# Cross-attention and mixture of experts: the second batch prepared inside the attention loop

**Profile.** The page is one execution under the profiler, slowest core; times in us unless marked ns, Lnnn a source line. Parts: engine busy times, 40 slices in busy tenths (PEclk is TensorE's granted clock), DMA queues, the critical chain, the costliest instruction groups (busy, mean ns, idle before and its releaser), DMA issues.

```text
span 508.5 us, 7077 instructions
## 1 busy us (share of the span) xinstructions
PE 464.0 (91%) x2540; PEld 290.0 (57%) x2540; DVE 413.1 (81%) x678; ACT 233.9 (46%) x320; POOL 147.8 (29%) x174
## 2 busy tenths in 40 slices
PE   0268889999999999999999999999999399999997
PEld 0257545655565555556555555556554255988875
DVE  5998999789879888977989798898979425678876
ACT  1556635555465555646464564546445111622000
POOL 4758750523223151322315052232505000000000
PEclk9878899999999999999999999999999699999999
DMA  8804032413422440342243144322314800000011
GB/s 196 250 21 43 1 33 72 44 30 40 98 42 25 102 43 25 39 105 42 24 104 37 27 43 103 44 24 43 31 33 42 266 3 22 23 0 1 2 41 41
DMA packets 36273, 28.00 MB, mean 55 GB/s; under 512 B 16744, under 2 KB 30064, under 8 KB 36240
## 3 DMA queue, kind: packets, MB, share of 16 engines
q0 software_dynamic: 6320, 8.53, 16.2%
q1 hardware_dynamic: 29920, 19.03, 12.8%
HBM read 17.98 MB, written 1.11 MB: 38 GB/s over the span
## 4 chain that ended last, share of the span: by engine, by line
PE 83%; DVE 9%; DMA 3%; issue 2%; ACT 2%; SPq 0%; DVEq 0%
PE psum L982 22%; PE psum L969 18%; PE psum L953 9%; PE psum L930 9%; PE psum L1109 9%; PE psum L913 4%; PE psum L1018 3%; PE psum L991 3%; PE psum L1025 2%; DVE probs L587 2%; DMA wo_sb<-in_L_xattn_Wo_dram 2%; DMA attn_T<-in_ctx_dram 1%; DVE probs L683 1%; DVE psum_acc L691 1%; DVE rs_b L570 1%
## 5 line engine op out<-in xcount | busy, mean ns | idle before, releaser
L349 POOL DMA_DIRECT2D k_rot<-k_sin x128 | 112.8, 1351 | 231.2 <-DVE k_rot L652 231.2
L466 ACT ACTIVATE probs<-psum 128x1024 f32<-128x1024 f32 x128 | 127.7, 1027 | 94.0 <-PE psum L969 93.3
L683 DVE TENSOR_SCALAR probs<-probs 128x1024 f32<-128x1024 f32 x128 | 88.3, 695 | 56.0 <-ACT probs L466 55.9
L982 PE MATMUL psum<-probs,v_sb 128*64 128x512 f32 x512 | 124.0, 605 | 0.0
L691 DVE TENSOR_TENSOR psum_acc<-psum_acc,probs 128x1024 f32<-128x1024 f32 x96 | 117.7, 1226 | 3.3
L982 PEld LDWEIGHTS psum<-probs,v_sb 128*64 128x64 f32 x512 | 31.1, 136 | 52.9 <-issue 39.9
L969 PE MATMUL psum<-q_hi,k_hi 64*128 64x512 f32 x256 | 58.0, 449 | 0.8 <-ACT probs L466 0.8
L969 PEld LDWEIGHTS psum<-q_hi,k_hi 64*128 64x128 f32 x256 | 24.2, 186 | 55.1 <-issue 49.0
L969 PE MATMUL psum<-q_lo,k_hi 64*128 64x512 f32 x256 | 50.8, 392 | 0.0
L969 PE MATMUL psum<-q_hi,k_lo 64*128 64x512 f32 x256 | 50.7, 391 | 0.0
L953 PE MATMUL psum<-wv_h,ctxT_h 128*128 128x256 f32 x128 | 39.8, 311 | 0.0
(11 more groups left out here) (139 smaller groups left out, 705.0 us busy)
## 6 DMA issues: line engine op xcount, KB each, us to landing
k_rot<-k_sin POOLq DMA_DIRECT2D x128, 64.0 KB, 3.1
rden_b<-rden_scratch SPq DMA_DIRECT2D x32, 128.0 KB, 2.9
attn_T<-in_ctx_dram SPq DMA_DIRECT2D x4, 512.0 KB, 6.8
wqk_raw<-in_L_xattn_Wq_dram SPq DMA_DIRECT2D x8, 256.0 KB, 3.2
wqk_raw<-in_L_xattn_Wkv_dram SPq DMA_DIRECT2D x8, 256.0 KB, 3.5
wv_raw<-in_L_xattn_Wkv_dram SPq DMA_DIRECT2D x8, 256.0 KB, 3.6
W_nat<-in_L_ffn_W_dram SPq DMA_DIRECT2D x1, 2048.0 KB, 12.7
x_sb<-in_x_dram SPq DMA_DIRECT2D x2, 512.0 KB, 4.6
```

What stands on the lines that cost most here:

```text
L349: pool.dma_start(k_rot[to, half, :], k_sin[of, half, :], accum_op=ALU.add).then_inc(k_swapped[half], 16)
L466: nc.scalar.activation(probs[:, c % P_SLOTS, :, :], scores[c % 2], ACT.Exp, scale=SCALE).then_inc(exp_done, 1)
L683: nc.vector.tensor_scalar(chunk(c), chunk(c), E_MIN, E_MAX, ALU.max, ALU.min).then_inc(clipped, 1)
L982: last = nc.tensor.matmul(o_ps[head_rows(h), :], v_sb[:, u // 2 % 2, j, at + h * DHEAD:at + (h + 1) * DHEAD], probs[:, c % P_SLOTS, h, :], ...
```

**Timings so far.**

- Time, median of 3 runs: 509.85 us (508.77 to 510.24)
- Time of the profiled execution: 510.5 us
- Its span: 508.5 us
- TensorE busy: 464.0 us (91%)
- VectorE busy: 413.1 us (81%)
- ScalarE busy: 233.9 us (46%)
- GpSimd busy: 147.8 us (29%)
- Mean granted TensorE clock, share of full speed: 0.973
- Chain that ended last: TensorE 83%, VectorE 9%, DMA 3% of the span

**Computes.**

```python
def layernorm(x): return (x - mean(x)) / sqrt(var(x) + 1e-5)
def attention(latents, context):
    lat = layernorm(latents) * lat_g + lat_b
    ctx = layernorm(context) * ctx_g + ctx_b
    q = heads(lat @ Wq); k, v = heads(ctx @ Wkv)
    k = rope(k, cos, sin)                     # k*cos + (halves of k swapped)*(-sin, sin)
    a = softmax(clip(q @ k.T * 64**-0.5, -11, 11))
    return merge(a @ v) @ Wo + bo
x = x + attention(layernorm(x), ctx_1024)     # x is normalised twice: here and as lat
x = x + experts(layernorm(x))                 # top 1 of 8 experts, capacity 128 rows each
```

**Modification.** Only the first batch is prepared ahead of the loop, as three blocks of 512 rows (context, x, context); the three blocks of the second batch are prepared in units 0 to 7 of the loop: statistics in units 0, 2, 4, normalisation by ScalarE in units 1, 3, 5, one transpose group in each of the units 1 to 6, its low part one unit later. VectorE instead of GpSimd takes the low parts, the first split of the weights is ScalarE's and VectorE's, and the bias is added to x by a DMA in the loop. The two normalisations of x become one, with `var*(1+EPS) + EPS*EPS` in place of `var + EPS`. Inverse roots in and behind the loop are computed on VectorE by three Newton steps from an integer guess, without ScalarE's Sqrt. cos and sin are loaded once each and spread fourfold by ScalarE. The first swap of k goes by plain DMAs into a buffer and an addition on VectorE. 24 transposes of the identity stand ahead of TensorE's first work. `attn_T` is laid out batch by batch.

```diff
+            def refine(n, to):
+                then(nc.vector.scalar_tensor_tensor(out=half_[:, :], in0=var[:, n, :], scalar=-0.5, in1=root[:, :],
+                                                    op0=ALU.mult, op1=ALU.mult))
+                then(nc.vector.tensor_tensor(step_[:, :], half_[:, :], root[:, :], ALU.mult))
+                then(nc.vector.scalar_tensor_tensor(out=to, in0=step_[:, :], scalar=1.5, in1=root[:, :],
+                                                    op0=ALU.add, op1=ALU.mult))
+            def inverse_std(n):
+                then(add_eps(n))
+                then(nc.vector.tensor_scalar(root[:, :].bitcast(INT32), var[:, n, :].bitcast(INT32), -0.5, float(ROOT_BITS),
+                                             ALU.mult, ALU.add))
+                refine(n, root[:, :])
+                refine(n, root[:, :])
+                refine(n, rstd[:, n, :])
...
+            def sum_first(half):
+                dve.wait_ge(swapped_first[half], 64)
+                dve.wait_ge(k_terms, 2 * (half + 1))
+                nc.vector.tensor_tensor(k_rot[:, half, :], k_rot[:, half, :], k_swap[:, half, :], ALU.add).then_inc(summed_first, 1)
...
 # VectorE ahead of the loop
-            x_stats(0)
-            ctx_stats(0)
-            normalise_rows(0)
-            stats_again(0)
-            normalise_x_again(0)
-            x_stats(1)
-            ctx_stats(1)
-            normalise_rows(1)
+            measure_rows(0)
+            low_qk_weights(0)
+            prepare_rows(0)
+            measure_rows(1)
+            low_turned(0)
+            prepare_rows(1)
+            low_turned(1)
+            measure_rows(2)
+            prepare_rows(2)
             dve.wait_ge(cs_copied, 4)
+            rope_terms(0, 0)
+            low_turned(2)
+            low_turned(3)
+            low_v_weights(0)
+            sum_first(0)
+            low_turned(4)
             low_q(0)
-            rope_terms(0, 0)
+            low_k(0, 0)
+            low_turned(5)
             rope_terms(0, 1)
-            stats_again(1)
-            normalise_x_again(1)
-            low_k(0, 0)
+            sum_first(1)
+            clip_and_sum(0)
             low_k(0, 1)
-            for g in range(CTX_TURNS, TURNS):
-                split_turned(1, g)
...
 # VectorE in the loop: unit u, slot jj
+                    if jj == 0 and 2 <= u <= TURNS + 1:
+                        low_turned(TURNS + u - 2)
...
+                    if u < BLOCKS and u % 2 == 0 and jj > 0:
+                        n = BLOCKS // 2 + u // 2
+                        rows, _ = rows_of(n)
+                        if jj == 1:
+                            dve.wait_ge(rows_loaded[n], 16)
+                            block_stats(n, rows, range(0, 2))
+                        elif jj == 2:
+                            block_means(n, block_stats(n, rows, range(2, NTB)))
+                        else:
+                            inverse_std(n)
+                            shift_rows(n)
...
 # ScalarE in the loop
+                    if u < BLOCKS and u % 2 and jj < 2:
+                        last = normalise_rows(BLOCKS // 2 + u // 2, range(2 * jj, 2 * jj + 2))
+                        if jj == 1:
+                            last.then_inc(act_normed, 1)
...
+                    if jj == 3 and 1 <= u <= TURNS:
+                        scale_turned(TURNS + u - 1)
...
 # TensorE
+            pe.wait_ge(consts_made, 1)
+            for n in range(24):
+                nc.tensor.transpose(piece_bank(0)[:, n % 4 * PART:(n % 4 + 1) * PART], ident[:, :], ident[:, :])
             for n in range(4):
                 turn_cs(n)
-            pe.wait_ge(turned_low, TURNS)
+            for g in range(4):
+                turn_rows(g)
+            project_k(0, 0)
+            for g in range(4, TURNS):
+                turn_rows(g)
             project_q(0)
-            project_k(0, 0)
             project_k(0, 1)
-            for p in range(V_PIECES):
-                turn_rows(1, p)
-                project_v(0, p)
-            for g in range(CTX_TURNS, TURNS):
-                turn_rows(1, g)
-            pe.wait_ge(turned_full, TURNS + CTX_TURNS)
+            project_v(0, 0)
+            project_v(0, 1)
             score(0)
             score(1)
+            project_v(0, 2)
+            project_v(0, 3)
...
+                    if jj == 2 and 1 <= u <= TURNS:
+                        turn_rows(TURNS + u - 1)
...
 # GpSimd: all low_turned, the splits of the weights and the addition of the bias go; in the loop:
+                if w == PAIRS - 1:
+                    pool.wait_ge(act_normed, BLOCKS - 1)
+                    pool.dma_start(x_sb[:, :, :], bo.rearrange("(o n) -> o n", o=1).unsqueeze(1).broadcast_to([PART, NT, DIM]),
+                                   accum_op=ALU.add).then_inc(bias_added, 16)
```

More of the change, by code:

```diff
@@ L8 @@
 FP32R = mybir.dt.float32r
+INT32 = mybir.dt.int32
 BF16 = mybir.dt.bfloat16
@@ L106, in xattn_moe_kernel @@
         lng = sb("lng", [PART, 4, KT])
-        bo_b = sb("bo_b", [PART, DIM])
+        sign = sb("sign", [PART, 1])
+        warm = sb("warm", [PART, 1])
         wg_sb = sb("wg_sb", [PART, KT, E])
         b_sb = sb("b_sb", [E, DIM])
[L110 to L118, removed]
+        bn = sb("bn", [PART, BLOCKS + 2, NTB, 6])
+        mv = sb("mv", [PART, BLOCKS + 2, NTB, 2])
+        var = sb("var", [PART, BLOCKS + 2, NTB])
+        std = sb("std", [PART, BLOCKS // BATCH, NTB])
+        root = sb("root", [PART, NTB])
+        half_ = sb("half", [PART, NTB])
+        step_ = sb("step", [PART, NTB])
+        rstd = sb("rstd", [PART, BLOCKS + 2, NTB])
+        shift = sb("shift", [PART, BLOCKS, NTB])
         ones_b = sb("ones_b", [PART, PART], BF16)
@@ L159, in xattn_moe_kernel @@
         scratch = nc.dram_tensor("rden_scratch", [2, 2 * N], FP32, kind="Internal").ap()
-        x_loaded = [sem(f"x_loaded_{half}") for half in range(BATCH)]
-        ctx_loaded = [sem(f"ctx_loaded_{n}") for n in range(2 * BATCH)]
+        rows_loaded = [sem(f"rows_loaded_{n}") for n in range(BLOCKS)]
         consts_loaded = sem("consts_loaded")
-        sin_negated = sem("sin_negated")
-        cs_loaded, tail_loaded, consts_made = sem("cs_loaded"), sem("tail_loaded"), sem("consts_made")
+        swapped_first, summed_first = [sem(f"swapped_first_{n}") for n in range(2)], sem("summed_first")
+        cs_loaded = [sem("cos_loaded"), sem("sin_loaded")]
+        cs_spread, tail_loaded, consts_made = sem("cs_spread"), sem("tail_loaded"), sem("consts_made")
         cs_turned, cs_copied = sem("cs_turned"), sem("cs_copied")
@@ L196, in xattn_moe_kernel, with rows_of, turned_of, turn_bank @@
         ffn_done, ffn_added, out_stored = sem("ffn_done"), sem("ffn_added"), sem("out_stored")
-        TURNS = KT * (ST // 4 + 1)
-        CTX_TURNS = KT * (ST // 4)
-        LAST_TURNS = TURNS - CTX_TURNS
+        TURNS = KT * BLOCKS // BATCH
         TURN_BANKS = (0, 1, 2, 3, 6, 7)
+        CS_BANKS = (2, 3, 6, 7)
         V_PIECES = ST // 2
[L204 to L212, removed]
+        def rows_of(n):
+            b_, i = divmod(n, BLOCKS // BATCH)
+            if i == 1:
+                return x_sb[:, b_ * NTB:(b_ + 1) * NTB, :], x_n[b_]
+            tiles = slice(4 * (i // 2), 4 * (i // 2) + 4)
+            return ctx_n[b_][:, tiles, :], ctx_n[b_][:, tiles, :]
+        def turned_of(g):
+            n, k = divmod(g, KT)
+            b_, i = divmod(n, BLOCKS // BATCH)
+            if i == 1:
+                cols = slice(b_ * N, (b_ + 1) * N)
+                return xT_h[:, k, cols], xT_l[:, k, cols], 0
+            cols = slice((b_ * ST + 4 * (i // 2)) * PART, (b_ * ST + 4 * (i // 2) + 4) * PART)
+            return ctxT_h[:, k, cols], ctxT_l[:, k, cols], 2
+        def turn_bank(g):
+            return psum[:, TURN_BANKS[g], :] if g < TURNS else den_ps
+        def turn_copy(g):
+            return full[:, g % 4, :] if g < TURNS else turn_buf[:, g % 2, :]
         def head_rows(h):
@@ L227, in q_bank @@
         def q_bank(w):
-            return piece_bank(pieces_before(w) + (0 if w == 0 else 1))
+            return piece_bank(pieces_before(w) + 1)
         def k_bank(w, half):
-            order = (1, 2) if w == 0 else (0, 2)
-            return piece_bank(pieces_before(w) + order[half])
+            return piece_bank(pieces_before(w) + 2 * half)
         def v_bank(group, p):
@@ L273, in spread_sums, with load_rows, swap_first @@
                                  scratch[u % 2:u % 2 + 1, h * N:(h + 1) * N].broadcast_to([DHEAD, N])).then_inc(rden_spread, 16)
[L275 to L285, removed]
+            def load_rows(n):
+                b_, i = divmod(n, BLOCKS // BATCH)
+                t0 = b_ * NTB if i == 1 else b_ * ST + 4 * (i // 2)
+                sp.dma_start(rows_of(n)[0], (x_v if i == 1 else ctx_v)[:, t0:t0 + 4, :]).then_inc(rows_loaded[n], 16)
+            def swap_first(half):
+                sp.wait_ge(k_terms, 2 * (half + 1))
+                for r in range(4):
```

(205 more changed lines are left out.)

124 lines of the change are left out of this document (59 added, 65 removed).

**Estimate beforehand.** VectorE, ScalarE and GpSimd in turn were taken to bound the preparation, TensorE the loop. 509.85 - 11.5 (earlier start) + 3 (transposes) + 3.5 (VectorE) - 0.5 (end) = 504.3 us; predicted 504 us, range 498 to 509.

**Outcome.** Change in run time: +0.63%.

Over 13 runs the changed kernel took 512.97 us (508.52 to 513.97) against 509.25 us (507.69 to 510.86) of the kernel before in 13 runs: ratio 1.0063, 95% interval 1.0043 to 1.0083. It is slower by about 0.6%. The span of the profiled execution is 511.2 us against 508.5 us.

What follows compares the result with a forecast made beforehand.

Steps and rivals of the forecast that it cites:

- the stage ahead of the loop: Ahead of the loop: first weighing near 51 us against 62.29 us before, 11 to 12 us gained.
- what the loop takes back: In the loop: about 3 us of transposes on TensorE plus 3.5 us for VectorE's added work, set against the gain.
- the six groups of transposes: In the loop, directly on TensorE: six groups of four transposes at up to 0.60 us, about 3 us lost.
- VectorE's extra work: In units 0, 2 and 4: statistics and small operations, over 4 us per block, 0.7 us per low part; 3.5 us in the sum.
- the block of rows prepared in unit 0: In unit 0 of the loop, which has no lead yet: VectorE's added work may lose 2 to 3 us.
- those of units 2 and 4: In units 2 and 4: VectorE's 3 to 4 us of idle time per unit should nearly hide the added work.
- The end of the kernel: At the kernel's end: two table loads go, mostly off the path, about 0.5 us gained.
- The way to a slower kernel: Units 0 to 7: VectorE's extra work delays clips and rotations, loop loses 12 to 15 us, near 513 us; slower: 0.10.

**Why the prediction was wrong.**

**The main cause of the slower kernel** is the one DMA of 1 MB that adds the bias to x in unit 6 of the loop, the largest single loss in the loop. It takes 18.4 us to land; in that time the 4 KB store of the inverted softmax sums takes 10.0 us instead of 1.4 us, VectorE waits 6.1 us for what follows from it, and TensorE loses 4.2 us against the kernel before in two slots of unit 7. With the bias left out the changed kernel took 507.61 us (ratio to the kernel before 0.9971, 0.9956 to 0.9987); with the same bias in eight DMAs, 507.49 us (0.9937, 0.9917 to 0.9957); and the kernel before, given only this DMA instead of GpSimd's additions, rose to 514.03 us (1.0082, 1.0045 to 1.0118). So this item is enough to turn the sign: without it the change is faster, by 0.3 to 0.6% and not by the 1% that was forecast. It is not alone in that: the order of instructions ahead of the loop, below, turns the sign too. Of the 8.2 us between the forecast and the two traces (5.5 us gained by the forecast, 2.7 us lost), this DMA makes 4.2 us and the stage ahead of the loop 5.0 us; the other terms come to about 1 us the other way.

**The step that failed first: what the loop takes back.** The prediction counted transposes on TensorE and work on VectorE, and left the bias DMA out of the sum, though it stood in the diff. It is issued in the middle of the loop, where transfers that the loop needs in every unit run beside it: the store of the sums, their spreading ahead of a multiplication, and the swap of k. A DMA beside the path was put at nothing, without a reason; it cost 4.2 us.

**The other terms of that step were about right.** The prediction gave 3 us to the six groups of transposes; they cost 3.5 us. It gave 3.5 us to VectorE's extra work, 2 to 3 us of it to the block of rows prepared in unit 0, and expected those of units 2 and 4 to be nearly hidden. At the heads of the units behind them, where TensorE waits for the rotated k, the three blocks cost 1.7, 0.8 and 0.8 us, 3.4 us together; in unit 0 itself TensorE waited 0.6 us less than before. That the sum comes out so close is in part luck: the first block was cheaper and the other two dearer than forecast.

**The mis-sized term: the stage ahead of the loop.** The prediction put the first weighing of values at 51 us, a gain of 11 to 12 us; it came at 55.78 us instead of 62.29 us, a gain of 6.5 us. The order of the instructions cost the difference: ScalarE idled 3.3 us for the swapped k with two groups of turned (transposed) rows waiting behind it, and the second projection of k waited for their low parts until 39.47 us. With these two groups put ahead of that wait, and nothing else changed, the first weighing came at 49.48 us, a gain of 12.8 us, and the kernel took 507.46 us (ratio to the kernel before 0.9944, 0.9925 to 0.9964), with the stall in unit 7 as before. The estimate took durations from the trace and followed the order of each engine too loosely. TensorE's clock alone gave less: with most of its gaps filled by transposes of the identity, whose results nobody uses, the granted clock between 26 and 46 us rose from 0.60 to 0.81, and the first weighing came 0.8 us earlier.

**The end of the kernel.** The prediction expected 0.5 us from two table loads less; the stage behind the loop gave nothing back (-0.2 us), while a shorter wait for the load of Wo gave 1.4 us, which it had not counted. The kernel before with only the bias DMA put in gained 1.6 us there, so that this wait need not have shortened by the change; its cause stays open.

**The way to a slower kernel** that the prediction named had the right time, 513 us, by luck, for the mechanism was another: not VectorE's extra work in the units 0 to 7, but VectorE waiting for a DMA in unit 7 alone.

**What to carry to other kernels.**

A large transfer that nothing in the loop waits for can still stop it, when small transfers of the loop's own chain run beside it: set its time to landing (18.4 us) against the slack of that chain, and cut it into pieces (eight of 4.7 us did no harm). Ahead of a loop, put on each in-order engine the work whose inputs are there before the instruction that waits for a round trip; here that order alone brought the start of the loop 6.3 us forward. And when work is moved from an idle stage into one that TensorE fills, its TensorE part is paid in full (0.59 us per group of four transposes).

**What was not expected of the hardware.**

One accumulating DMA of 1 MB in rows of 1 KB took 18.4 us, about 57 GB/s, where a plain load of 512 KB from the context took 6.4 us at the median; put into the kernel before, it took 19.4 us. During it a 4 KB store on another queue took 10.0 us (11.5 us in the kernel before with this DMA) instead of 1.4 us at the median, and the 64 KB swaps of k on its own queue 6.6 us (6.4 us) instead of 3.2 us.

The Trainium skill, page "DMA: Bandwidth & Descriptors", section "Queues, rings and completion order", says that each DMA engine takes turns between its queues packet by packet, and also that the write of a semaphore waits for all earlier writes of that DMA engine, across its queues. No run here shows which of the two, if either, made the store take 10.0 us.

TensorE's granted clock fell after short waits in the loop too: with waits of 0.4 and 2.0 us in unit 7 it was 0.67 from 235 to 240 us, a mixture of 2.4 and 1.2 GHz, and the stage behind the second wait took 4.7 us instead of 3.2 us, 1.5 us on top of the waits. 24 transposes at the very start, with TensorE idle again behind them, changed the time by nothing that could be measured (512.57 us without them).
